# Eleven slots, another order of the output tiles, and upsampling from 64 low positions in half of TensorE's rows

**Profile.** How to read it: one execution, slowest core, us unless ns; L and a number is a source line. 1 busy time by engine, 2 the same in 40 slices (tenths; PEclk the granted TensorE clock), 3 DMA queues, 4 the chain that set the end, 5 groups by cost and what they waited for, 6 DMA issues and landing times.

```text
span 1051.5 us, 11745 instructions; the slowest of 8 cores (1031.7 to 1051.5 us)
## 1 busy us (share of the span) xinstructions
PE 851.5 (81%) x3879; PEld 519.2 (49%) x3890; DVE 745.7 (71%) x827; ACT 788.5 (75%) x1062; POOL 650.6 (62%) x647
## 2 busy tenths in 40 slices
PE   0055888899888888988889888998889999999960
PEld 0023445465555555555545554655555666655530
DVE  2154779697878887888787796978778654676760
ACT  0666789888969897989797998889696543567860
POOL 4377777768776877777777777687867300434310
PEclk9996799899989998999898998999898888889985
DMA  9999999999999999999999999999997242689998
GB/s 282 338 345 339 344 340 342 343 341 341 344 344 338 344 340 343 339 336 340 339 339 337 338 338 343 334 344 340 340 337 257 81 160 80 219 293 295 368 354 310
DMA packets 25468, 330.48 MB, mean 314 GB/s; under 512 B 2624, under 2 KB 3648, under 8 KB 5824
## 3 DMA queue, kind: packets, MB, share of 16 engines
q1 hardware_dynamic: 25408, 329.73, 92.3%
HBM read 296.17 MB, written 33.55 MB: 314 GB/s over the span
## 4 chain that ended last, share of the span: by engine, by line
PE 32%; DMA 29%; ACT 20%; POOL 7%; issue 6%; DVE 2%; POOLq 1%; SPq 0%; ACTq 0%; DVEq 0%
DMA slots<-item 27%; ACT slots L479 12%; PE ps L1276 9%; PE ps L937 7%; POOL slots L363 6%; PE ps L1041 4%; ACT slots L507 3%; PE ps L1237 2%; DMA wp_n<-w_proj 2%; ACT L507 2%; PE ps L953 1%; PE ps L1033 1%; PE ps L1017 1%; PE ps L1005 1%; PE ps L990 1%
## 5 line engine op out<-in xcount | busy, mean ns | idle before, releaser
L479 ACT ACTIVATE slots<-slots 128x4096 uint8<-128x4096 f32 x128 | 476.3, 3733 | 29.9 <-DMA slots<-item 29.7
L363 POOL TENSOR_TENSOR slots<-slots 128x2048 f32<-128x2048 f32 x95 | 430.2, 4537 | 84.0 <-DMA slots<-item 62.3
L633 DVE TENSOR_REDUCE slots<-slots 128x256 f32<-128x2048 f32 (+1 forms) x128 | 361.3, 2827 | 33.4 <-POOL slots L363 33.3
L937 PE MATMUL ps<-slots 128*128 128x512 f32 x512 | 271.3, 667 | 2.9 <-POOL slots L405 2.9
L937 PEld LDWEIGHTS ps<-slots 128*128 128x128 f32 x512 | 100.3, 211 | 96.5 <-issue 95.8
L507 ACT ACTIVATE slots<-ps,neg_max 128x256 f32<-128x256 f32 x256 | 118.4, 490 | 30.0 <-DVE neg_max L687 17.4
L953 PE MATMUL ps<-slots 128*128 128x256 f32 x512 | 134.8, 397 | 5.4 <-POOL slots L405 5.4
L953 PEld LDWEIGHTS ps<-slots 128*128 128x128 f32 x512 | 95.6, 196 | 46.7 <-issue 32.0
L687 DVE TENSOR_REDUCE neg_max<-ps 128x4 f32<-128x1024 f32 x64 | 78.1, 1220 | 49.1 <-PE ps L990 48.8
L898 DVE TENSOR_TENSOR slots<-slots,ps 128x1024 f32<-128x1024 f32 x64 | 77.7, 1220 | 27.2 <-ACT ps L609 25.1
L990 PE MATMUL ps<-slots 32*128 32x256 f32 x512 | 74.9, 411 | 26.0 <-ACT slots L507 14.8
(11 more groups left out here) (103 smaller groups left out, 963.2 us busy)
## 6 DMA issues: line engine op xcount, KB each, us to landing
slots<-item SPq DMA_DIRECT2D x139, 2048.0 KB, 18.8
out<-slots SPq DMA_DIRECT2D x14, 2048.0 KB, 27.2
out<-slots SPq DMA_DIRECT2D x8, 512.0 KB, 17.4
slots<-w_qkv_t SPq DMA_DIRECT2D x1, 3072.0 KB, 28.0
wp_n<-w_proj SPq DMA_DIRECT2D x1, 1024.0 KB, 22.1
con<-tables SPq DMA_DIRECT2D x1, 460.0 KB, 3.3
```

Of the source, the lines that this page charges most:

```text
L363: pool.tensor_tensor(paired_rows[m % 2].rearrange("p (a r w) -> p a r w", r=2, w=W), rows[:, :, 0:2, :], rows[:, :, 2:4, :], ALU.add)\
L479: act.activation(junk[:, n % 2, :], slots[:, s, :], ACT.Square, bias=slots[:, s, 0:1], scale=-1.0, accum_out=sumsq[:, b % 2, t:t + 1]).the ...
L633: dve.tensor_reduce(dst, src, AX.XY, ALU.add).then_inc(pooled_done, 1)
L937: last = pe.matmul(bank(lc), lhsT=pooled[:, t, lc * P:(lc + 1) * P], rhs=w_t[:, t, 0:2 * TD], start=(t == 0), stop=(t == TILES - 1), skip_ ...
```

**Old kernel.**

| what | before |
|---|---|
| median of 3 runs | 1053.06 us (1052.44 to 1054.3) |
| the profiled execution: its own time, its span | 1053.32 us, 1051.5 us |
| spans of the 8 cores | 1031.7 to 1051.5 us |
| busy: TensorE, ScalarE, VectorE, GpSimd | 851.5, 788.5, 745.7, 650.6 us |
| DMA, tenths in 40 slices | 9999999999999999999999999999997242689998 |
| PE, tenths in 40 slices | 0055888899888888988889888998889999999960 |
| DMA queue of loads and stores | 329.73 MB |

**Reference program.**

```python
xr = gn(x).reshape(b, c, 16, 4, 16, 4).mean(axis=(3, 5))   # group norm, 32 groups; mean of 4x4 pixels
qkv = einsum('bchw,oc->bohw', xr, w_qkv)                   # 3 x 256 channels at 16 x 16 positions
# 8 heads of 32: q and k normalised to unit length
attn = softmax(einsum('bhld,bhmd->bhlm', q, k) * temperature)
out = einsum('bhlm,bhmd->bhld', attn, v)                   # 256 channels x 16 x 16
out = resize(out, (b, 256, 64, 64), 'bilinear')
out = einsum('bchw,oc->bohw', out, w_proj)                 # 1024 channels
mean, var = out.mean(axis=(0, 2, 3)), out.var(axis=(0, 2, 3))   # over the whole batch
return x + (out - mean) * rsqrt(var + eps) * gamma + beta
```

**Modification.**

- Six stream slots instead of five, and eleven slots in all; five reloads instead of six behind the first stores. `SCRATCH`, the new size given for the dynamic DMA scratch, and smaller tables make room.
- The first two output tiles are tiles 0 and 1 of the last item but one (`EARLY`). They are projected (in bank 2) and split before the last item's statistics, and the first unit is upsampled ahead of them too.
- Each block of eight output rows is upsampled out of its own 64 low positions: blocks 2u and 2u+1 use rows 0 to 63 and 64 to 127 of TensorE. `project` writes four units of 128 positions, half by half, out of a padded `att`, instead of three windows.
- The transposed projection weights come from the host, and both weights are loaded behind the stream instead of one ahead of it with a transpose on the chip.
- The first two tiles' batch statistics are made together; of fifteen warming products one is left. Some steps of the attention change places on TensorE, VectorE and ScalarE.

```diff
-STREAM, SLOTS = 5, 10
+STREAM, SLOTS = 6, 11
+EARLY = 2
+KEPT = range(EARLY, EARLY + STREAM)
-ORDER = [(1, t) for t in range(KEPT_FROM, TILES)] + [(1, t) for t in range(KEPT_FROM)] \
-    + [(0, t) for t in range(KEPT_FROM, TILES)] + [(0, t) for t in range(KEPT_FROM)]
+ORDER = [(0, t) for t in range(EARLY)] + [(1, t) for t in range(KEPT_FROM, TILES)] \
+    + [(1, t) for t in range(EARLY)] + [(0, t) for t in range(KEPT_FROM, TILES)]
...
-        low32 = o_sb[:, :, :].rearrange("p c n -> p (c n)")[:, 0:3 * P]
-        low_rest = con[:, 0:3 * P]
-        low = sb("low", [P, 2, PARTS, 3 * P], BF16)
+        low = sb("low", [P, 2, PARTS, LOWS], BF16)
...
-            sp.dma_start(wp_n[:, :, :], w_proj.rearrange("(o p) n -> p o n", p=P)).then_inc(wp_landed, 16)
             load(0, 2)
             sp.dma_start(w_t, w_qkv_t.rearrange("(j p) n -> p j n", p=P)).then_inc(w_landed, 16)
             for b in range(B):
                 for t in range(3 if b == 0 else 0, TILES):
                     load(b, t)
+            sp.dma_start(wp_t[:, :, :], w_proj_t.rearrange("(c p) n -> p c n", p=P)).then_inc(wp_t_landed, 16)
+            sp.dma_start(wp_n[:, :, :], w_proj.rearrange("(o p) n -> p o n", p=P)).then_inc(wp_n_landed, 16)
...
+            def project(i):
+
+                own, o = ORDER[i]
+                pe.wait_ge(wp_t_landed, 16)
+                pe.wait_ge(att_copied, B - OWN + own + 1)
+                wait(pe, added, (i - 2) * UNITS)
+                wait(pe, low_copied, i)
+                for u in range(UNITS):
+                    for cc in range(CC):
+                        for half in range(2):
+                            rows = slice(half * NEED, (half + 1) * NEED)
+                            last = pe.matmul(bank(project_bank(i))[rows, u * P:(u + 1) * P],
+                                             lhsT=att_rows(own, cc, u, half),
+                                             rhs=wp_t[:, cc, o * P:(o + 1) * P], start=(cc == 0),
+                                             stop=(cc == CC - 1), skip_group_check=True)
+                last.then_inc(low_done, 1)
+
+            def upsample(i, u):
+
+                for part in range(PARTS):
+                    for half in range(2):
+                        blk, rows = 2 * u + half, slice(half * NEED, (half + 1) * NEED)
+                        last = pe.matmul(bank(blk), lhsT=low_parts(i)[part][rows, u * P:(u + 1) * P],
+                                         rhs=up[rows, blk * 8:(blk + 1) * 8, :], start=(part == 0),
+                                         stop=(part == PARTS - 1), skip_group_check=True)
+                last.then_inc(upsampled, 1)
...
             turn_e(b, 3)
-            turn_back(a)
+            project(0)
             mix(b, 3)
-            keep_warm(3, 0)
             turn_output(b)
-            keep_warm(2, 0)
+            keep_warm(1, 0)
+            project(1)
             position_mean(b)
+            gram_product(b)
             turn_back(b)
-            gram_product(b)
...
-            project(0)
-            covariance(B - 1)
-            keep_warm(2, 0)
+            pe.wait_ge(up_ready, 1)
+            pe.wait_ge(split, 1)
+            upsample(0, 0)
             pe.wait_ge(cov_added, B)
-            bn_products([0], [7])
-            project(1)
-            pe.wait_ge(up_ready, 1)
+            bn_products([0, 1], [6, 7])
...
-                    for blk in (2 * u, 2 * u + 1):
-                        for part in range(PARTS):
-                            w = WINDOW_OF[blk]
-                            last = pe.matmul(bank(blk), lhsT=low_parts(i)[part][:, w * P:(w + 1) * P],
-                                             rhs=up[:, blk * 8:(blk + 1) * 8, :], start=(part == 0),
-                                             stop=(part == PARTS - 1))
-                    last.then_inc(upsampled, 1)
+                    upsample(i, u)
...
-    nc = bacc.Bacc("TRN2", target_bir_lowering=False, num_devices=CORES)
+    nc = bacc.Bacc("TRN2", target_bir_lowering=False, num_devices=CORES,
+                   dynamic_dma_scratch_size=SCRATCH)
```

More of the change, by code:

```diff
@@ L34 @@
 GROUP = CH // 32
+SCRATCH = 256
 HEADS, DH = 8, 32
@@ L58 @@
 KEPT_FROM = TILES - STREAM
-ORDER = [(1, t) for t in range(KEPT_FROM, TILES)] + [(1, t) for t in range(KEPT_FROM)] \
-    + [(0, t) for t in range(KEPT_FROM, TILES)] + [(0, t) for t in range(KEPT_FROM)]
+EARLY = 2
+KEPT = range(EARLY, EARLY + STREAM)
+ORDER = [(0, t) for t in range(EARLY)] + [(1, t) for t in range(KEPT_FROM, TILES)] \
+    + [(1, t) for t in range(EARLY)] + [(0, t) for t in range(KEPT_FROM, TILES)]
 TILE_OF = [t for _, t in ORDER[:TILES]]
-SLOT_OF = [((B - 1) * TILES + t) % STREAM for t in range(KEPT_FROM, TILES)] \
-    + list(range(STREAM, SLOTS))
+SLOT_OF = list(range(STREAM, STREAM + EARLY)) \
+    + [((B - 1) * TILES + t) % STREAM for t in range(KEPT_FROM, TILES)] \
+    + list(range(STREAM + EARLY, SLOTS))
 SLOT_OF += SLOT_OF[:len(ORDER) - SLOTS]
@@ L66 @@
 UNITS = PIX // UNIT
-WINDOWS = (0, 5, 8)
-WINDOW_OF = (0, 0, 0, 1, 1, 1, 2, 2)
+LOWS = UNITS * P
 PARTS = 3
+EDGE = LOW
+PADDED = POS + EDGE
+NEED = 4 * LOW
 def bilinear():
@@ L95, in constants, with program @@
     for r in range(H):
-        rows[:, r] = u[r, WINDOWS[WINDOW_OF[r // 8]] + p // LOW]
+        unit, half = divmod(r // 8, 2)
+        for q in range(4):
+            low = 4 * unit - 1 + 2 * half + q
+            if 0 <= low < LOW:
+                rows[half * NEED + q * LOW:half * NEED + (q + 1) * LOW, r] = u[r, low]
     cols = u[:, p % LOW].T
     return np.concatenate([ident, group, gram, rows, cols], axis=1).astype(np.float32)
-def program(nc, items, w_qkv_t, w_proj, consts, out):
+def program(nc, items, w_qkv_t, w_proj, w_proj_t, consts, out):
     item_rows = [x.rearrange("c h w -> c (h w)") for x in items]
@@ L144, in program, with att, att_rows @@
         ones = sb("ones", [P, P])
-        att = sb("att", [P, OWN, CC, POS])
+        att_pad = sb("att_pad", [P, OWN * CC * PADDED + EDGE])
+        def att(own, cc):
+            start = (own * CC + cc) * PADDED + EDGE
+            return att_pad[:, start:start + POS]
+        def att_rows(own, cc, u, half):
+            start = (own * CC + cc) * PADDED + u * NEED + half * 2 * LOW
+            return att_pad[:, start:start + NEED]
         a_t = sb("a_t", [P, LC, TD])
@@ L153, in program, with low32, low_rest @@
         o_sb = sb("o_sb", [P, CC, POS])
-        low32 = o_sb[:, :, :].rearrange("p c n -> p (c n)")[:, 0:3 * P]
-        low_rest = con[:, 0:3 * P]
-        low = sb("low", [P, 2, PARTS, 3 * P], BF16)
-        half = 3 * P // 2
+        low32_late = o_sb[:, :, :].rearrange("p c n -> p (c n)")
+        rest_late = con[:, 0:LOWS]
+        low32_early, rest_early = late[:, 16384:16384 + LOWS], late[:, 16896:16896 + LOWS]
+        def low32(i):
+            return low32_early if i < EARLY else low32_late
+        def low_rest(i):
+            return rest_early if i < EARLY else rest_late
+        low = sb("low", [P, 2, PARTS, LOWS], BF16)
+        half = LOWS // 2
         a_t_flat = a_t[:, :, :].rearrange("p l n -> p (l n)")
@@ L232, in place_loads @@
             stage1 = len(range(s, B * TILES, STREAM)) if s < STREAM else 0
-            again = sum(SLOT_OF[j] == s for j in range(STREAM, i + 1))
+            again = sum(SLOT_OF[j] == s for j in range(i + 1) if j not in KEPT)
             return 16 * (stage1 + again)
@@ L270, in bn_group @@
         def bn_group(i):
-            return [k for k in (2 * i + 1, 2 * i + 2) if k < TILES]
+            return [2 * i, 2 * i + 1] if 1 <= i < TILES // 2 else []
         block = ctx.enter_context(nc.Block())
@@ L304, in _ @@
             sp.wait_ge(pooled_done, (B - 1) * TILES + LAST_PAIRED[-1] + 1)
-            reload(STREAM)
+            reload(0)
             sp.wait_ge(qk_done, B * LC)
-            reload(STREAM + 1)
-            reload(STREAM + 2)
+            reload(1)
+            reload(EARLY + STREAM)
             sp.wait_ge(squared, B * TILES)
             sp.wait_ge(scored, B * ROUNDS)
-            reload(STREAM + 3)
+            reload(EARLY + STREAM + 1)
+            sp.wait_ge(split, EARLY)
             sp.wait_ge(cov_done, B)
-            reload(STREAM + 4)
+            reload(EARLY + STREAM + 2)
             def store_units(i):
@@ L365, in pair_rows, with split_low @@
                     .then_inc(paired, 1)
+            def split_low(i):
+                pool.wait_ge(low_copied, i + 1)
+                part = low_parts(i)
+                pool.tensor_tensor(low_rest(i), low32(i), part[0], ALU.subtract)
+                pool.tensor_tensor(part[1], low32(i), part[0], ALU.subtract)
+                pool.drain()
+                pool.tensor_tensor(part[2], low_rest(i), part[1], ALU.subtract)\
+                    .then_inc(split, 1)
             def chunk_stats(b, i):
@@ L440, in _ @@
             normalise_chunk(b, 2)
+            split_low(0)
+            split_low(1)
             def bn_power(ks):
```

(64 more changed lines are left out.)

138 lines of the change are left out of this document (67 added, 71 removed).

**Predicted.** TensorE was taken to set the pace from the first upsampling on, with DMA alone at the end. One reload fewer (6 us), fuller DMA (7) and an earlier first store (9) sum to 22 us, giving 1031 us, range 1018 to 1045.

**Outcome.** Change in run time: -1.3%.

The change took the kernel from 1053.95 us (median of 10 runs, 1050.93 to 1056.28) to 1040.22 us (9 runs, 1037.30 to 1042.36): a ratio of 0.9869 with a 95% interval of 0.9852 to 0.9886, 13.7 us less. The profiled execution took 1045.78 us, more than any of the nine; its span is 1044.0 us.

The account below looks back on a forecast made before the run.

Parts of the forecast that it names:

- Deeper streaming wins nothing: Stream, up to about 800 us: the kernel already reads at a full DMA share, so deeper streaming has nothing to win.
- The halves overlap, upsampling falls from 5.18 to about 3.1 us: Upsampling on TensorE, per tile: pairs on different array rows overlap by about 1.65, so 5.18 us falls to about 3.1.
- TensorE then falls below ScalarE and DMA becomes the limit sooner: From the first upsampling on: TensorE at 5.5 us falls below ScalarE's roughly 6.2, so DMA limits sooner.
- One reload fewer, 6 us: Bytes behind the start of the stores: one reload fewer, 2.1 MB at 350 GB/s, gains 6 us.
- DMA filled at the start of the stores by the faster TensorE, 7 us: Start of the stores: filling the DMA share lost while TensorE was late, 0.35 of 20 us, gains about 7 us.
- An earlier first store, 9 us: Ahead of the stores: fewer warming products 4, weights behind the stream 3, a projection off the way 2; about 9 us.
- The weight moved behind the stream: Load stream: 1 MB of weights moves behind the stream, gaining 3 us toward an earlier first store.
- a projection leaves the way to the first statistics, 2 us gained: Ahead of the first statistics: one projection leaves the way, gaining 2 us toward an earlier first store.
- fourteen warming products leave the queue, 4 us gained: TensorE's queue: fourteen of fifteen warming products leave, 0.53 us each, half of it in waits anyway, gaining 4 us.

**Why the prediction was right in direction, and where its sum failed.**

The measured time, 1040.2 us, lies inside 1018 to 1045, but the forecast gain was 22 us and the measured one 13.7. Main cause of the outcome: on the median core of the profiled executions the last projection of the stream ends 13.6 us earlier, and the stretch from the first addition to the end is 12.4 us shorter; between the two, TensorE's clock fell to half on all eight cores, for 3 to 24 us, and the two slowest cores, both at half clock for 20 us or more, lost 11 us there. With the waits at those spots covered by eight warming products no core fell, and the stretch from the last projection to the first addition took 48.6 us on every core, in place of 50.1 to 61.5 us. On the slowest core 8 us more were lost behind the first addition (145.1 us to the end, against 136.7 us on a core that had fallen nearly as long); no run isolates these.

- *Deeper streaming wins nothing*: right. With loads held to five tiles the last projection ended at 835.8 us against 834.9.
- *The halves overlap, upsampling falls from 5.18 to about 3.1 us*: right. At full clock 24 full-row products took 5.31 us; twelve half-row ones took 1.47 us, so 24 take 2.9. Projection took 1.97 us, forecast 2.4.
- *TensorE then falls below ScalarE and DMA becomes the limit sooner*: half right. TensorE's busy share fell from 19.9 to 14.1 of 20 us, but a tile at full clock takes 6.80 us as before (6.73; at a clock of 0.81 it is 7.3 us in place of 7.9), because projection, two copies, scaling and addition follow each other through one PSUM bank. The forecast compared the sums of each engine and did not follow that loop. With full rows put back the additions took 119.0 us against 110.8 us, and first addition to end only 1 to 3 us more. The Trainium skill, "TensorEngine Tiling (Array Packing)", section "PSUM Bottleneck", says that tiling speeds up TensorE and not the emptying of PSUM. The trace agrees: two copies, scaling and additions make 4.5 of the loop's 6.8 us.
- *One reload fewer, 6 us*: right. With the eleventh slot unused the stretch from the first addition to the end grew from 136.8 to 143.3 us.
- *DMA filled at the start of the stores by the faster TensorE, 7 us*: near in size, the cause right only in part. The stretch from the first addition to the end shrank by 12.4 us in all; less the 6.5 us of the reload, 5.9 remain, and the DMA share of the 20 us behind the first addition rose from 0.61 to 0.77 in the median core. But with full rows put back it was still 0.72, and the stretch only 1.2 us longer than that of the kernel after the change on the same chip. The rest of the gain was not isolated; that the first two output tiles stand ready ahead of the statistics was not taken back alone.
- *An earlier first store, 9 us*: the failed step. The first addition, which the first store follows, came 11.6 us earlier on the median core (898.5 to 886.9 us), but only 1.4 us on the slowest (900.3 to 898.9). That the median came near the forecast is luck, as two of its three terms failed. The weight moved behind the stream brought 2.5 us (forecast 3). The new order of the last item's steps, which the forecast did not price, brought 5.3 us; together that is 7.8 us, as much as the 7.9 us between the cores at full clock (840.0 us before, in the middle of two cores, 832.1 us after, of four). Cores that ran at 0.81 gained more, about 12 us; no run isolates why.
- Within that step, *a projection leaves the way to the first statistics, 2 us gained*: not so. The chain ahead of the first statistics held one projection before the change (1.34 us) and holds two after it (1.97 and 1.90 us). Cores that kept full clock throughout took 44.6 us from the last projection to the first addition before; with three warming products put back after the change, three such cores took 48.3 us.
- Within that step, *fourteen warming products leave the queue, 4 us gained*: wrong in sign. On the slowest core the granted clock fell to 0.5 behind 1.41 us of idle time, with 1.17 us more to follow, and scores took 2.08 us instead of 1.27. With three products put back at the first spot, and a mix back ahead of it, three cores kept full clock and five fell at the next two waits (1.32 and 0.88 us); with eight back, none fell. At full clock the stretch took 48.3 us with three products and 48.6 us with eight: the five more, with one more step moved, cost 0.3 us. On one chip the kernel after the change took 1045.3 us, and with the eight products, and even 1 MB more in front, 1038.6 us. The intervals of those two ratios overlap (0.9780 to 0.9965, 0.9758 to 0.9905), so the traces settle that the clock falls behind the uncovered waits, and the times only its rough cost: some 4 us by the ratios, 7 us by the medians. The runs that put products back also moved one or two steps of the attention into the waits; products alone were not tested.

The Trainium skill, "TensorE: Matmul & The Clock Gate", section "Part 1: The HAM clock gate", says that an idle TensorE is gated to 1.2 GHz and that activity lifts the gate. The trace agrees in the level and the direction: 0.50 of 2.4 GHz behind the idle spots, and never there once they were covered, though each spot was short (1.41 and 1.17 us) and TensorE worked between them.

**What to carry to other kernels.**

Filler work on an engine is not a cost to be summed: before it is taken out, look at the waits that it covers, and at TensorE's clock behind them, on every core, since the slowest of eight sets the time. When an engine that seems to set the pace is made faster, follow one tile through its buffers; if the loop through a shared bank is as long as the old pace, nothing is won but slack. Bytes behind the first store of a DMA-bound end count in full, and so do bytes in front of a DMA-bound stream.

**What the runs showed of the hardware.**

- At idle spots of 0.9 to 1.6 us, two in a row with 1 to 4 us of matmuls between them, the clock fell to half. In the six profiled kernels that left the spots open all 48 cores fell, for 3 to 24 us; in the one with three products five of eight did; in the three with eight products none of 24, and in the kernel before none of eight. On the slowest core of the kernel after the change the clock was 0.50 from 842 to 866 us, and 0.81 from then on. What decides how long a fall lasts was not tested.
- Six cores of the kernel before ran the last item at 0.81, two at 1.00, and took 50.0 and 44.6 us to the first addition. Those two are a pair on the die whose other pair ran at 0.81. What decides between 0.81 and 1.00 was not tested.
- Half-row products overlap whether their halves are issued in turn or three and three: six took 0.82 and 0.83 us by the records. The ends of matmuls in a trace are modelled, so this is a statement on the records.
